# Attention in a hybrid layer: values projected ahead of q and k, the splits moved inside the heads, and masks moved from TensorE to VectorE

**Profile.** How to read it: one execution, slowest core, us unless ns; L and a number is a source line. 1 busy time by engine, 2 the same in 40 slices (tenths; PEclk the granted TensorE clock), 3 DMA queues, 4 the chain that set the end, 5 groups by cost and what they waited for, 6 DMA issues and landing times. The chain is left out here.

```text
span 1707.5 us, 24285 instructions
## 1 busy us (share of the span) xinstructions
PE 1432.5 (84%) x7556; PEld 743.0 (44%) x7581; DVE 1075.8 (63%) x1818; ACT 733.5 (43%) x1170; POOL 683.1 (40%) x476
## 2 busy tenths in 40 slices
PE   5888988988866599959988887888888878998995
PEld 2333333433332266636653333333334335665664
DVE  6899999999988344315535557766656664432443
ACT  4556646655532144424532253343242344443442
POOL 4588778768745504561006000000000600151752
PEclk9899999999967699989997988987888889999998
DMA  6223222111810212231133021122020310122233
GB/s 178 99 75 124 75 75 75 53 71 75 143 50 15 90 32 72 58 101 50 54 69 89 15 58 29 31 56 57 2 56 25 77 61 27 43 82 40 69 82 97
DMA packets 109940, 112.19 MB, mean 66 GB/s; under 512 B 27810, under 2 KB 100644, under 8 KB 105236
## 3 DMA queue, kind: packets, MB, share of 16 engines
q1 hardware_dynamic: 101428, 93.58, 20.1%
q0 software_dynamic: 8416, 17.38, 3.4%
HBM read 77.94 MB, written 32.59 MB: 65 GB/s over the span
## 5 line engine op out<-in xcount | busy, mean ns | idle before, releaser
L704 POOL TENSOR_TENSOR dbu<-u,wd_sb 128x1024 f32<-128x1024 f32 x128 | 300.4, 2352 | 115.1 <-DVE h L1892 113.1
L2066 DVE TENSOR_TENSOR hid<-sg,score 128x512 f32<-128x512 f32 x156 | 107.2, 687 | 283.7 <-PE score L1390 274.6
L1332 PE MATMUL score<-hc,ident 128*128 128x512 f32 x512 | 259.1, 631 | 6.3 <-DVE gated L1869 6.3
L1892 DVE TENSOR_TENSOR_SCAN h<-bank,dbu 128x512 f32<-128x512 f32 x176 | 209.1, 1210 | 25.2 <-ACT bank L995 13.2
L995 ACT ACTIVATE bank<-dt,a_neg 128x512 f32<-128x512 f32 x176 | 120.3, 687 | 171.6 <-DVE h L1892 162.0
L807 POOL TENSOR_TENSOR qk_r<-qk_f,qk_p 128x1024 f32<-128x1024 f32 x8 | 17.0, 2122 | 412.7 <-ACT qk_p L1054 412.7
L1407 PEld LDWEIGHTS bank<-wd_sb,hidT 128*128 128x128 f32 x1248 | 153.9, 194 | 50.2 <-issue 49.9
L1407 PE MATMUL bank<-wd_sb,hidT 128*128 x1248 | 167.6, 278 | 3.9 <-ACT hidT L1026 3.3
L1026 ACT ACTIVATE hidT<-score 128x512 f32<-128x512 f32 x156 | 93.0, 596 | 177.9 <-PE score L1398 176.7
L1390 PE MATMUL bank<-wg_sb,xgT 128*128 x312 | 167.3, 619 | 2.0 <-ACT xgT L1012 2.0
L1390 PE MATMUL score<-wu_sb,xgT 128*128 x312 | 164.5, 610 | 0.0
(11 more groups left out here) (260 smaller groups left out, 2182.3 us busy)
## 6 DMA issues: line engine op xcount, KB each, us to landing
wd_sb<-b_rows SPq DMA_DIRECT2D x32, 1024.0 KB, 4.7
xg<-sorted_x SPq DMA_DIRECT2D x156, 64.0 KB
sorted_y<-y_sb SPq DMA_DIRECT2D x117, 64.0 KB
qk_parts<-qk_p SPq DMA_DIRECT2D x8, 768.0 KB, 3.7
qs<-qk_parts SPq DMA_DIRECT2D x96, 64.0 KB
ks<-qk_parts SPq DMA_DIRECT2D x96, 64.0 KB
wd_sb<-in_L_ffn_Wdown_dram SPq DMA_DIRECT2D x2, 2048.0 KB, 9.0
sorted_x<-zeros SPq DMA_DIRECT2D x1, 2574.0 KB, 27.6
```

What stands on the lines that cost most here:

```text
L704: nc.gpsimd.tensor_tensor(dbu[:, n % 2, :, :], u[:, p, :, :], b_sb[:, n % (2 * QUAD), None, :].to_broadcast([P, J, L]), ALU.mult).then_inc ...
L1332: mm = nc.tensor.matmul(bank_y[j][:, :], ident[:, :], hc[:, q, j, :], start=(n == 0), stop=(n == NS - 1))
L1892: vec.tensor_tensor_scan(h[:, n % 2, j, :], decay[(J * n + j) % DECAYS][:, :], dbu[:, n % 2, j, :], 0.0, ALU.mult, ALU.add).then_inc(s_h, 1)
L2066: vec.tensor_tensor(hid[:, p, :], sg[:, p, :], bank[2 + p][:, :], ALU.mult).then_inc(s_hd, 1)
```

**Starting point.**

| | before |
|---|---|
| median of 3 runs | 1700.32 us (1699.18 to 1700.92) |
| profiled execution, its own time | 1709.32 us |
| its span | 1707.5 us |
| TensorE busy | 1432.5 us (84%) |
| VectorE busy | 1075.8 us (63%) |
| ScalarE busy | 733.5 us (43%) |
| GpSimd busy | 683.1 us (40%) |
| mean granted TensorE clock | 0.911 |

**Computes.**

```python
i, j = jnp.arange(n)[:, None], jnp.arange(n)[None, :]
mask = (j % 32 == 0) | (jnp.abs(i - j) <= 64)
qkv = x @ w_qkv + b_qkv                      # d = 128, 16 heads of 8
scores = jnp.einsum('bhid,bhjd->bhij', q, k) * 8 ** -0.5
attn = jax.nn.softmax(jnp.where(mask, scores, -jnp.inf), axis=-1)
out = jnp.einsum('bhij,bhjd->bhid', attn, v) # then @ w_out + b_out
```

**Modification.** In every `att_project` the values (and the far values) come before q and k, and VectorE drains them in that order. ScalarE no longer splits batch b+2 at the end of step b: in step b+1 it does the first rounding ahead of head 1 and the second ahead of head 5. The first sum into the bank of q waits until VectorE has drained q and k. Steps 1 and 5 mask all 16 heads on VectorE (it was 8), and step 6 masks 12 (it was 8).

```diff
-    ALL, EVEN, EARLY = range(NH), range(0, NH, 2), range(NH // 2)
+    ALL, EVEN, EARLY = range(NH), (), range(R)
...
                     def att_step(b, p, i, more=True, at_head=None, turn=None):
 
+                        at_head = dict(at_head or {})
+                        if not (isinstance(b, int) and b == 0):
+                            at_head[1] = lambda: att_split(b + 1, 1 - p, (0,))
+                            at_head[5] = lambda: att_split(b + 1, 1 - p, (1,))
                         att_exps(b, p, at_head, more_heads=True)
...
                         att_split_max(b + 1, 1 - p, i)
-                        if more:
-                            att_split(b + 2, p)
...
             def att_project(b, p):
...
-                for c in range(2):
-                    mm = nc.tensor.matmul(bank[6 + c][:, :], wqkv_sb[:, ts(c, D)], xt[:, p, :], start=True, stop=True)
-                mm.then_inc(a_qk, 1)
-
                 if not (isinstance(b, int) and b == 0):
                     pe.wait_ge(a_mx, NH * b)
                 for t in range(TB):
...
                 mm.then_inc(a_v, 1)
+                for c in range(2):
+                    mm = nc.tensor.matmul(bank[6 + c][:, :], wqkv_sb[:, ts(c, D)], xt[:, p, :], start=True, stop=True)
+                mm.then_inc(a_qk, 1)
...
                     pe.wait_ge(a_ef, G * b + g + 1)
 
+                    if g == 0:
+                        pe.wait_ge(a_qf, b + 1 if last else b + 2)
...
             def att_inputs(b, p):
 
+                dve.wait_ge(a_v, b + 1)
+
+                if not (isinstance(b, int) and b < 2):
+                    dve.wait_ge(a_pv, NH * (b - 1))
+                att_values(p, bank[2])
+                att_far_values(p, bank[4]).then_inc(a_va, 1)
                 dve.wait_ge(a_qk, b + 1)
 
                 if not (isinstance(b, int) and b == 0):
                     dve.wait_ge(a_sp, 2 * b)
                 vec.tensor_scalar(qk_f[:, 0, :], bank[6][:, :], bqk_sb[:, 0:1], DH ** -0.5, ALU.add, ALU.mult)
                 vec.tensor_scalar(qk_f[:, 1, :], bank[7][:, :], bqk_sb[:, 1:2], None, ALU.add).then_inc(a_qf, 1)
-                dve.wait_ge(a_v, b + 1)
-
-                if not (isinstance(b, int) and b < 2):
-                    dve.wait_ge(a_pv, NH * (b - 1))
-                att_values(p, bank[2])
-                att_far_values(p, bank[4]).then_inc(a_va, 1)
```

**Forecast.** Each attention step was taken as one chain: projections, masked heads, next scores needing landed stacks. Gains 3.3 + 6.6 + 2.5 + 2 - 1, about 13 us of 1700.3, gave 1687 us, 8 times in 10 between 1675 and 1699.

**Outcome.** Run time went up by 1.8%.

| | before | after |
|---|---|---|
| median | 1700.62 us (4 runs, 1699.18 to 1703.40) | 1731.82 us (4 runs, 1727.39 to 1733.30) |
| ratio | 1 | 1.0177, 95% interval 1.0155 to 1.0200 |
| profiled execution, its own time | 1709.32 us | 1733.30 us |
| its span | 1707.5 us | 1731.5 us |
| mean granted TensorE clock | 0.911 | 0.888 |

The change made the kernel 31 us slower. A ratio given with an interval is an estimate from the runs and can differ by up to 0.4% from the quotient of the two medians beside it. The page of the kernel after: its engines, and the row of TensorE's clock in 40 slices of the span (tenths of full speed).

What follows compares the result with a forecast made beforehand.

Steps and rivals of the forecast that it cites:

- slower way: Rival: stacks land 5 us later every step, TensorE idles before scores, clock halves; some 2 us in six steps, about 1712; slower 0.09.
- 40 mask matmuls of 0.455 us: Layer-norm steps (16 each) and the step after (8): mask matmuls leave TensorE, 18.2 us in all, about a third to show.
- 4.5 us of this: Mask work in the forecast's sum: some 2.5 us in steps 5 and 6 together, two in step 1.
- ample room for the loads: Step 4, at clock 0.59, lasted so long its stacks have ample room; it gains its 3.3 us.
- The front of the heads stage: Values go first and both roundings move behind later heads, so the first exponential comes 3.3 us sooner.
- the 9.9 us that steps 4 to 6 were to bring: Gain from the sooner first exponential: 3.3 us in step 4 and 3.3 each in steps 5 and 6.
- The loads: Store about 4.1 us later, stacks landing 22.8 us after it, at about 1143, against next scores begun at 1142.62.
- steps 2 and 3 no gain: Steps 2 and 3 gain nothing, because the load of the stacks becomes their limit.

**Why the prediction was wrong.**

Below, the heads stage of a step runs from ScalarE's rounding of that batch's row maxima to the start of the next batch's scores, and the stacks are the terms of q and k that 24 loads bring back from DRAM and that those scores wait for.

The prediction was 1687 us, faster by 13, with a range of 1675 to 1699; the kernel took 1731.8 us, slower by 31. It had named a slower way (stacks 5 us late, TensorE idle before the scores, its clock falling there) at about 1712 us.

**The main cause: TensorE stood at half clock for longer, and the stacks of q and k came late.** In steps 1, 3, 4 and 5 the heads ran at a mean clock of 0.64 or 0.65 for 42 to 44 us, where steps 1, 3 and 5 had run at 0.81 to 0.87 for 36 to 38 us. In step 2 the heads kept their clock, and the next scores then waited 8.3 us for their stacks (2.0 and 0.95 us in steps 5 and 6). With the stack loads halved, in the otherwise changed kernel, those waits went and the time was 1717.2 us, 1.0111 of the kernel before instead of 1.0177. With 48 redundant mask matmuls added on TensorE on top of that, it was 1700.5 us, level with the kernel before, at 0.9993 of it. So late loads, with what follows from them, are between a third of the loss (by these ratios) and a half (by the medians, 14.7 of 31.2 us), and the half clock is the rest.

**The step that failed: the time of a stage was added up from durations, and the clock under it taken as given.** The prediction booked 40 mask matmuls of 0.455 us as a saving, a third of 18.2 us to show (its sum then holds 4.5 us of this, and not the 6.1 that a third would be). The masks moved alone, with nothing else changed, cost 11.6 us (1714.1 against 1702.6 us); with the 40 matmuls run on TensorE as well, VectorE still doing its masks, the kernel was at 0.9964 of the one before. So the matmuls that were counted as a burden were part of what brought the clock back early in most steps, and VectorE's extra masks cost nothing that can be seen. The trace before held the warning: the heads stage of its step 4, with the same work as step 3, took 45.1 us instead of 36.4, at 0.62 instead of 0.81. The prediction used that step as one with ample room for the loads, not as a sign that any step may fall into it.

**The front of the heads stage, up to the first exponential: nearly right in its size, wrong in what it was worth.** The first exponential was to come 3.3 us sooner; it came 3.0 us sooner (4.59 instead of 7.58 us after the rounding of the maxima). But the two roundings of 1.06 and 1.05 us did not vanish, they went in between the exponentials. Step 2 is the fair comparison, with the same clock (0.85) and the wait taken off: 41.88 - 8.29 = 33.6 us against 34.35, a gain of 0.8 us and not 3.3. With the stack loads halved it took 33.5 us. Of the 9.9 us that steps 4 to 6 were to bring by this, some 2.3 would be left by that, an estimate.

**The loads: right mechanism, too small.** The store was to be 4.1 us later and was 5.2 (15.2 instead of 10.0 us after the rounding of the maxima). In step 2 the traffic of the loads then ended 25.6 us after the store (1070.94 to about 1096.5), and TensorE started 1.2 us behind that. The prediction took 22.8 us from step 3; step 2 of the kernel before had needed 19.4 (1059.31 to about 1078.7). So in step 2 the stacks landed some 11 us later than before, and more of that came from slower loads (6.2 us) than from the later store (5.2 us). The prediction gave steps 2 and 3 no gain for this and no loss, as it measured the room in step 3, whose next scores began 36.4 us after the rounding. In step 2 they had begun after 34.4, so by its own figures some 2.5 us would have been lost there. Step 2 lost 8.3 us to the wait; why its loads took longer stays open.

**The slower way.** It had the lateness of the stacks and a fall of the clock behind an idle TensorE. That fall is there: TensorE had nothing to do from 1089.4 to 1097.7 us, and the clock was at half before the scores began and for 5.5 us more.

```profile
1089.40:1093.00 3.60, 0.00 (x0) 0.00 (x0) 0.00 (x0) 1.11 (x2) 0.00 (x0) 1.00 0.59 78
1093.20:1097.69 4.49, 0.00 (x1) 0.01 (x2) 0.00 (x0) 0.00 (x0) 0.00 (x0) 0.50 0.38 47
1097.69:1103.20 5.51, 5.51 (x83) 1.84 (x84) 3.44 (x5) 0.00 (x0) 0.00 (x0) 0.50 0.00 0
```

The Trainium skill, page "TensorE: Matmul & The Clock Gate", section "HAM oscillation — how this bites in real kernels", describes this: a wait for a DMA between groups of matmuls sends TensorE back to its lower clock, and the next group starts cold. The trace agrees. But it cost little here: from the start of the scores to the next rounding of the maxima it took 23.4 us in step 2 against 22.5 before, and VectorE was busy for 20.3 of the 23.4. The dear stretches lay in the heads, where that slower way did not look.

**What stays open.** Which pattern of work brings the clock back within a stage was not isolated. The work in the stage is not all of it: with the masks alone moved, steps 2 and 3, whose work had not changed, fell to a clock of 0.71 and 0.70, and step 4 rose to 0.81. Added matmuls also shift in time all that follows them, and no run parts the two. The splits inside the heads are not needed for the loss: with only the splits put back to the end of the step, the kernel took 1727.1 us (1710.6 to 1731.7, the slower ones at the lower clock). The order of the values was never changed alone. With only the masks put back it took 1718.9 us, and TensorE waited 35.2 us for stacks in all. The parts do not add up step by step, since slow heads hide late stacks and quick heads lay them bare.

**What to carry to other kernels.**

Before matmuls are taken off TensorE, look at the granted clock of the stage: where it falls and comes back within the stage, redundant-looking matmuls may be paying for the clock, and a trial that keeps them in place costs a line or two. Add them only where a long half-clock stretch stands: in two steps without one, eight added matmuls cost 2.1 and 1.3 us. When a chain has a transfer at its end, an earlier start of one branch is worth nothing if another branch starts the transfer later; compute the slack of the transfer in the fastest stage, not in the mean one. Of equal stages in one trace, read the slowest as a state that the others may enter.

**What the runs showed of the hardware.**

Time and clock go together from run to run of one and the same kernel. Thirteen runs of the kernel before on one chip ran from 1692.02 us at a mean granted clock of 0.922 to 1712.99 us at 0.907. Taking the time at half clock as 2 x (1 - clock) x span, that is 264 and 318 us, and a straight line through the 13 runs gives 0.35 us of time for each us at half clock; nineteen runs on another chip, 1689.36 to 1718.74 us, give 0.40. A difference of 1% between two kernels can thus be one of clock, and three or four runs of each may not show how wide the spread is: the kernel with the splits put back had 21 us between its fastest and slowest.

TensorE can be busy for 29.6 of 30.5 us and stay at half clock all that time (step 3 after). In step 4 with half-size stack loads the stretch was 30.5 us as well, and with eight matmuls more in that stage 10 us. The Trainium skill, page "TensorE: Matmul & The Clock Gate", section "What's actually happening", says that the throttled state is the default and that activity releases it. The added matmuls bear that out, but the busy share of the profile does not tell when the release comes: it was 97% in those 30.5 us.

The 24 stack loads did not take the same time in every step: from the first issue to the end of the traffic it was about 15.7 us in step 2 of the kernel before (1063.03 to 1078.7) and 18.9 us in step 3 (1120.09 to 1139.0), and in the kernel after 21.8 us in step 2 (1074.66 to 1096.5) and 17.3 us in step 3 (1139.96 to 1157.25). This was only seen, and no run tested it.
